# Counting edges per source beside an earlier stage of a graph network kernel, with a narrower query sum and an earlier key scatter

## The chip, the cores and the metric

The kernel runs on one core of one Trainium2 chip. The metric is device time in microseconds (us) of one execution; a median of three runs is given. Engines are written as in the profile: PE is TensorE (PEld its weight loads), DVE is VectorE, ACT is ScalarE, POOL is GpSimd, SP is SyncE, which issues most plain transfers.

## What is computed

A graph of 6,250 nodes with 128 features has 206,250 edges (src, dst), sorted by dst. Four layers follow each other: an edge MLP, a two-step SAGE layer, a graph attention layer, and a graph convolution. The change touches the SAGE and the attention layer:

```python
def _sage_conv(x, src, dst, W_l, b_l, W_r, n_nodes):
    msgs = x[src]
    summed = segment_sum(msgs, dst, num_segments=n_nodes)
    cnt = segment_sum(ones, dst, num_segments=n_nodes)
    aggr = summed / jnp.maximum(cnt, 1.0)[:, None]
    return aggr @ W_l + b_l + x @ W_r
...
# attention, 4 heads: row = src, col = dst
q_agg = segment_sum(h_q[col], row)
k_act = leaky(x @ Wk.T)
scores = k_act[row] * q_agg[col]
mx = segment_max(scores, row)[row]
ex = jnp.exp(scores - mx)
sm = segment_sum(ex, row)[row]
alpha = ex / (sm + 1e-08)
h_prime = segment_sum(alpha.mean(axis=1)[:, None] * h_proj[col], row)
```

The attention sums over src, while the edges lie sorted by dst. So the kernel sorts the edges by source itself: it counts the edges of every source, makes the first place of every source from running sums of the counts, and scatters a record per edge to its place.

## The kernel before, in words

Nodes lie as 49 tiles of 128 (A = 49), edges as 1,616 columns of 128 (T = 1616), handled in 202 units of S = 8 columns (NS = 202). A unit's edges belong to one or two tiles of targets; a small table kept in SBUF says from which to which, and every engine that needs it loads three numbers of it into registers at the start of a unit (`unit_visits`, L269). There are 250 visits for the 202 units. Stages are blocks with a barrier between them; inside one, each engine runs its own program, and semaphores order them.

**First SAGE sum** (`segment_sum`, name `sum_sage1`). Per unit, ACT stages 8 columns of indices (L573, L574), POOL issues 8 indirect gathers (L559) into one of two buffers, DVE makes one-hots of the targets (L413, L418), PE multiplies the gathered rows by them into PSUM (L448), and DVE adds the result to the sums (L402, L404). ACT may stage unit g once PE has entered unit g-1 (`unit_done`, L440). Beside it, `TileLinear` multiplies one node tile per two units (L475 to L507).

**Query sums** (`query_sums`). For each unit: DVE makes a one-hot of the targets from a row of dst read from HBM (L344), PE looks up the four query values of every edge with it (`queries`, L1614, between a zeroing matmul L1613 and a closing one L1618), DVE makes two one-hots of the source, of its high digit (49 wide, L1582) and of its low digit (128 wide, L1584), sums the three parts of the looked-up values (L1565), multiplies them into the high one-hot (L1572), and PE multiplies the low one-hot by that product into one accumulator (`products`, L1624). Each edge's row has F = 5 columns: four query values and a 1 that counts the edge. The order on an engine is written out by `skewed`: DVE does in step k the target one-hot of unit k and the rest of unit k-1, PE the lookup of unit k and the product of unit k-2. After the loop DVE splits the sums into three bf16 parts (L304 to L308), copies out the counts (L1590), PE makes running sums of them (L1630, L1631), and DVE the first place of each source and where to put its key (L1592 to L1602).

**Sort** (`sort_by_source`). POOL first scatters the key values, one indirect DMA for each of 49 tiles (L1693), then 8 indirect DMAs of records per unit (L1703). Meanwhile DVE splits the value table into parts (L304 to L308), then makes ranks in the loop (L1786 to L1797); ACT makes the one-hot of the low digit as |iota - low| in 8 activations (L1821) and 1 - that, cut at 0, in one (L1826), and copies the records (L1841, L1847). The next record buffer and rank wait until the scatters two units before have landed (`scattered`).

## Time and profile before

| | us |
|---|---|
| median of 3 runs (lowest to highest) | 14221.81 (14217.4 to 14231.29) |
| the profiled execution's own time | 14223.18 |
| its span | 14221.5 |
| PE busy, DVE busy, ACT busy, POOL busy | 7891.1, 6877.9, 4798.8, 7844.0 |

The profile page shows one execution. Each stage has its own limit, so the shares over the whole span say little; the stages are read apart, by windows of the span. A group line gives an instruction's line in the kernel, its engine, output and inputs, how often it ran, busy time and mean duration, and the idle time just before it with what ended it. In a timeline a row gives start, duration and the idle time before, where there is any.

### The profile page before, as it was taken

What the parts mean: (1) busy time and instruction counts of PE and PEld (TensorE: products, weight loads), DVE (VectorE), ACT (ScalarE), POOL (GpSimd) and SP (SyncE); (2) the same over time, 40 slices, a digit from 0 to 9 for tenths busy, and PEclk for the clock granted to TensorE, in tenths of its full rate; (3) what the DMA queues carried; (4) which work ended last, traced back from release to release, by engine and by line L of the source; (5) the groups of instructions that cost most, each with busy time, mean ns of one, the idle gap of its engine ahead of it and who ended that gap; (6) DMA issues with size and microseconds to landing.
All of it is one profiled execution on the core that took longest, in us unless ns stands there. A gap on an engine that the chain in (4) does not pass through costs nothing. (4 is left out here: it accounts for less than half of the span.)

```text
span 14221.5 us, 252461 instructions
## 1 busy us (share of the span) xinstructions
PE 7891.1 (55%) x51671; PEld 6965.8 (49%) x51873; DVE 6877.9 (48%) x20273; ACT 4798.8 (34%) x17674; POOL 7844.0 (55%) x8160
## 2 busy tenths in 40 slices
PE   5777777774444444444446785666663078444443
PEld 4666666664444334443335664555553077343333
DVE  6777777774222222222226987555553866322222
ACT  4666666662000000000001003777774066222222
POOL 3555555555777776777770004777774000677776
PEclk8888888886666666666668997666665599666666
DMA  2111111111222222222222112444448165222222
GB/s 64 51 51 51 50 50 52 49 52 48 52 52 52 52 52 56 52 52 52 52 52 53 49 49 81 126 124 125 126 125 88 16 159 144 52 52 52 52 52 57
DMA packets 909112, 950.67 MB, mean 67 GB/s; under 512 B 387359, under 2 KB 648444, under 8 KB 908796
## 3 DMA queue, kind: packets, MB, share of 16 engines
q0 software_dynamic: 260128, 534.29, 14.1%
q1 hardware_dynamic: 648924, 415.72, 12.6%
q8 instruction: 21, 0.34, 0.0%
q14 instruction: 39, 0.32, 0.0%
HBM read 813.60 MB, written 135.81 MB: 67 GB/s over the span
## 5 line engine op out<-in xcount | busy, mean ns | idle before, releaser
L559 POOL DMA_INDIRECT sum_sage_rows<-tabH,sum_sage_index_stage x3232 | 3049.3, 943 | 1170.7 <-issue 997.8
L448 PE MATMUL sum_sage_acc<-sum_sage_rows,sum_sage_onehot 128*128 128x130 f32 (+1 forms) x8000 | 1705.3, 403 | 2353.1 <-DMA sum_sage_rows<-tabH,sum_sage_index_stage 2353.1
L448 PEld LDWEIGHTS sum_sage_acc<-sum_sage_rows,sum_sage_onehot 128*128 128x128 f32 x8000 | 1602.5, 308 | 2462.2 <-issue 2460.4
L930 POOL DMA_INDIRECT mlp_ga<-tabA,mlp_index_stage x1616 | 1621.1, 1003 | 1491.1 <-ACT mlp_index_stage L1019 1031.7
L559 POOL DMA_INDIRECT sum_gcn_rows<-tabX,sum_gcn_index_stage x1616 | 1532.4, 948 | 1258.5 <-SPq L545 740.4
L1703 POOL DMA_INDIRECT sorted_edges<-sort_record,sort_rank x1616 | 1569.1, 971 | 572.7 <-issue 461.7
L418 DVE TENSOR_TENSOR sum_sage_onehot<-sum_sage_local_keys,sum_sage_iota_row 128x512 f32<-128x512 f32 x1000 | 678.9, 687 | 2235.0 <-PE sum_sage_acc L448 2218.5
L448 PE MATMUL sum_gcn_acc<-sum_gcn_rows_scaled,sum_gcn_onehot 128*128 128x128 f32 x4000 | 853.4, 403 | 1206.2 <-ACT sum_gcn_rows_scaled L581 1206.2
L448 PEld LDWEIGHTS sum_gcn_acc<-sum_gcn_rows_scaled,sum_gcn_onehot 128*128 128x128 f32 x4000 | 801.6, 308 | 1258.1 <-issue 1256.8
L581 ACT ACTIVATE sum_gcn_rows_scaled<-sum_gcn_rows,kept_one_w 128x128 f32<-128x128 f32 x1616 | 494.0, 388 | 1497.3 <-DMA sum_gcn_rows<-tabX,sum_gcn_index_stage 1497.3
L418 DVE TENSOR_TENSOR sum_gcn_onehot<-sum_gcn_local_keys,sum_gcn_iota_row 128x512 f32<-128x512 f32 x500 | 339.5, 687 | 1183.3 <-PE sum_gcn_acc L448 1176.2
L1821 ACT ACTIVATE sort_spread<-kept_iota_row,sort_less_low 128x128 f16<-128x128 f32 x1616 | 493.4, 410 | 1120.0 <-POOL sort_earlier L1689 1120.0
L448 PE MATMUL mlp_acc<-mlp_msg_weighted,mlp_onehot 128*128 128x128 f32 x4000 | 747.5, 365 | 222.2 <-DVE mlp_onehot L418 220.1
L1888 PE MATMUL sort_psV<-sort_value_query_parts,sort_target_onehot 128*128 x6000 | 688.1, 309 | 281.9 <-DVE sort_target_onehot L344 281.9
L448 PEld LDWEIGHTS mlp_acc<-mlp_msg_weighted,mlp_onehot 128*128 128x128 f32 x4000 | 699.1, 273 | 272.7 <-issue 272.3
L1888 PEld LDWEIGHTS sort_psV<-sort_value_query_parts,sort_target_onehot 128*128 128x128 bf16 x6000 | 625.1, 142 | 386.8 <-issue 375.4
L1624 PE MATMUL query_sums_acc<-query_sums_prod,query_sums_low_onehot 128*128 128x245 f32 x3232 | 760.6, 390 | 0.6 <-DVE query_sums_prod L1572 0.5
L1624 PEld LDWEIGHTS query_sums_acc<-query_sums_prod,query_sums_low_onehot 128*128 128x128 f32 x3232 | 628.6, 200 | 61.7 <-DVE query_sums_prod L1572 1.4
L448 PE MATMUL sum_attention_acc<-_attention_values_scaled,sum_attention_onehot 128*128 128x128 f32 x4768 | 560.3, 278 | 119.1 <-ACT _attention_values_scaled L681 79.4
L1024 ACT ACTIVATE mlp_squares<-mlp_psU 128x128 f32<-128x128 f32 x1616 | 420.1, 273 | 592.6 <-PE mlp_psU L1092 592.6
L681 ACT ACTIVATE _attention_values_scaled<-sum_attention_values,by_source_weightF 128x128 f32<-128x128 f32 x1616 | 483.0, 387 | 399.6 <-DMA sum_attention_values<-sorted_edges 214.0
L448 PEld LDWEIGHTS sum_attention_acc<-_attention_values_scaled,sum_attention_onehot 128*128 128x128 f32 x4768 | 541.5, 193 | 138.0 <-issue 138.0
(398 smaller groups left out, 15886.0 us busy)
## 6 DMA issues: line engine op xcount, KB each, us to landing
sum_attention_values<-sorted_edges SPq DMA_DIRECT2D x101, 1024.0 KB
mlp_target_rows<-dst_row SPq DMA_DIRECT2D x202, 256.0 KB, 3.3
sum_sage_rows<-tabH,sum_sage_index_stage POOLq DMA_INDIRECT x3232
query_sums_target_rows<-dst_row SPq DMA_DIRECT2D x202, 256.0 KB, 3.1
sort_target_rows<-dst_row SPq DMA_DIRECT2D x202, 256.0 KB
sort_source_rows<-src_row SPq DMA_DIRECT2D x202, 256.0 KB
sort_low_rows<-src_low_row SPq DMA_DIRECT2D x202, 256.0 KB
mlp_ga<-tabA,mlp_index_stage POOLq DMA_INDIRECT x1616
```

The lines of the kernel that those rows point to most:

```text
L418: dve.tensor_tensor(self.onehot[:, h * G:h * G + G, :], bcast(self.local[:, h * G:h * G + G], P), bcast_mid(self.iota[:], G), ALU.is_equal ...
L448: pe.matmul(self.acc[:, bank, 0:self.width], self.onehot[:, j, :], row(j), start=j == 0, stop=j == S - 1).then_inc(self.product_done, 1)
L559: pool.indirect_dma_start(data[:, q, j, 0:C], None, source, bass.IndirectOffsetOnAxis(ap=stage[:, q, j:j + 1], axis=0),).then_inc(landed[q ...
L581: act.activation(scaled[:, q, j, :], data[:, q, j, :], ACT.Copy, scale=scale[:, bass.ds(g * S + j, 1)]).then_inc(scaled_ready, 1)
L681: act.activation(scaled[:, b % 2, j, :], data[:, b, j, :], ACT.Copy, scale=weightF[:, bass.ds(u * S + j, 1)]).then_inc(scaled_ready, 1)
L930: pool.indirect_dma_start(ga[:, p, j, :], None, tabA, bass.IndirectOffsetOnAxis(ap=stage[:, p, j:j + 1], axis=0),).then_inc(landed[p], 16)
L1024: ins = act.activation(junk[:, layer, j, :], squares[:, q, j, :], ACT.Square, accum_out=var[:, q, layer, j:j + 1])
L1624: ins = pe.matmul(acc[:], low[:, p, j, :], prod[:, p, j, :], start=False, stop=False)
L1703: pool.indirect_dma_start(sorted_edges, bass.IndirectOffsetOnAxis(ap=rank[:, p, j:j + 1], axis=0), record[:, p, j, :], None).then_inc(scat ...
L1821: ins = act.activation(spread[:, j, :], z.iota[:], ACT.Abs, bias=less_low[:, bass.ds(u * S + j, 1)])
L1888: return pe.matmul(psV[:, e // 2, e % 2 * W:e % 2 * W + W], onehot, parts[:, bass.ds(tile, 1), i, :].rearrange("p a f -> p (a f)"), start= ...
```

## The change

Three edits. The counts per source leave the query sums: `SourceCounts` makes them beside the first SAGE sum, with f16 one-hots (low digit on ACT, high digit on DVE) and 8 more matmuls per unit on PE, called at the start of each unit's products (`meanwhile`). The query sums keep four columns instead of five, and their low one-hot is made by ACT in the two-step way of the sort stage, from an iota row in PSUM; places are worked out before the loop, and POOL scatters the keys beside the loop. In the sort stage the key load, the key scatter and the negated low digits go.

```diff
@@ Scatter.tensor
         pe.wait_ge(self.product_done, before * S + S)
         pe.sem_inc(self.unit_done, 2)
+        if meanwhile is not None:
+            meanwhile()
         with pe.Fori(before, after) as v:
...
+class SourceCounts:
...
+    def start_vector(self, dve):
+        link = Link(dve, self.links)
+        link(dve.tensor_scalar(self.tiles[:], self.z.tile_base[:], -1.0 / P, None, ALU.mult))
+        link(dve.tensor_copy(self.key[:], self.z.srcF[:]))
+        link(dve.tensor_scalar(self.digit[:], self.key[:], 7, None, ALU.arith_shift_right))
+        link(dve.tensor_copy(self.high_digit[:], self.digit[:]))
+        link(dve.tensor_scalar(self.key[:], self.key[:], P - 1, None, ALU.bitwise_and))
+        dve.tensor_scalar(self.less_low[:], self.key[:], -1.0, None, ALU.mult).then_inc(self.digits_ready, 1)
+
+    def vector(self, dve, u, p):
+        if not peeled(u):
+            dve.wait_ge(self.counted, u - 1)
+        dve.tensor_tensor(self.high[:, p, :, :], bcast(self.high_digit[:, bass.ds(u * S, S)], self.z.A),
+                          bcast_mid(self.tiles[:], S), ALU.is_equal).then_inc(self.high_ready, 1)
+
+    def scalar(self, act, u, p):
+        if opening(u):
+            act.wait_ge(self.digits_ready, 1)
+        else:
+            act.wait_ge(self.low_ready, u)
+        for j in range(S):
+            ins = act.activation(self.spread[:, j, :], self.z.iota[:], ACT.Abs, bias=self.less_low[:, bass.ds(u * S + j, 1)])
+        ins.then_inc(self.spreads, 1)
+        act.wait_ge(self.spreads, u + 1)
+        if not peeled(u):
+            act.wait_ge(self.counted, u - 1)
+        act.activation(self.low[:, p, :, :], self.spread[:], ACT.Relu, bias=self.z.ones[:, 0:1], scale=-1.0
+                       ).then_inc(self.low_ready, 1)
...
+    def tensor(self, pe, u, p):
+        pe.wait_ge(self.high_ready, u + 1)
+        pe.wait_ge(self.low_ready, u + 1)
+        for j in range(S):
+            ins = pe.matmul(self.acc[:], self.low[:, p, j, :], self.high[:, p, j, :], start=False, stop=False)
+        ins.then_inc(self.counted, 1)
...
@@ segment_sum, ACT
-                    unit_pairs(act, z.NS, z.A, (lambda i: beside.fetch(act, i), None), (indices, 0),
-                               (lambda i: beside.copy(act, i), None), (indices, 1))
+                    unit_pairs(act, z.NS, z.A, (lambda i: beside.fetch(act, i), None), (indices, 0), (low_onehots, 0),
+                               (lambda i: beside.copy(act, i), None), (indices, 1), (low_onehots, 1))
@@ query_sums
-    F = 5
+    F = 4
@@ POOL
+                pool.wait_ge(keys_in, 16)
+                pool.wait_ge(places_ready, 1)
+                pool.wait_ge(cleared, 16)
+                for a in range(A):
+                    pool.indirect_dma_start(key_start, bass.IndirectOffsetOnAxis(ap=z.key_place[:, a:a + 1], axis=0),
+                                            node_keys[:, a, :], None).then_inc(keys_placed, 16)
@@ DVE
-                def one_hots(u, p):
+                def high_onehots(u, p):
                     if not peeled(u):
-                        dve.wait_ge(used, u - 1)
                         dve.wait_ge(prod_ready, u - 1)
                     cols = bass.ds(u * S, S)
                     dve.tensor_tensor(high[:, p, :, :], bcast(z.srcHigh[:, cols], A), bcast_mid(tiles_row[:], S),
-                                      ALU.is_equal)
-                    dve.tensor_tensor(low[:, p, :, :], bcast(z.srcLow[:, cols], P), bcast_mid(z.iota[:], S),
-                                      ALU.is_equal).then_inc(onehots, 1)
+                                      ALU.is_equal).then_inc(high_ready, 1)
@@ ACT, new in this stage
+                    for j in range(S):
+                        ins = act.activation(spread[:, j, :], iota[:], ACT.Abs, bias=z.less_low[:, bass.ds(u * S + j, 1)])
...
+                    act.activation(low[:, p, :, :], spread[:], ACT.Relu, bias=z.ones[:, 0:1], scale=-1.0
+                                   ).then_inc(low_ready, 1)
@@ sort_by_source, POOL
-                pool.wait_ge(keys_in, 16)
-                for a in range(A):
-                    pool.indirect_dma_start(key_start, bass.IndirectOffsetOnAxis(ap=z.key_place[:, a:a + 1], axis=0),
-                                            node_keys[:, a, :], None).then_inc(keys_placed, 16)
```

How the instructions move is shown at three places. The first is DVE, one step in the body of the query sums' loop, before: the load of the table's numbers for the next unit (L269) comes right behind the product.

```order
L1582 TENSOR_TENSOR query_sums_high_onehot<-sorting_srcHigh,query_sums_tiles_row 128x392
L1584 REGISTER_ALU
L1584 TENSOR_TENSOR query_sums_low_onehot<-sorting_srcLow,kept_iota_row 128x1024
L1565 TENSOR_REDUCE query_sums_rows<-query_sums_psQ 128x8x4
L1572 TENSOR_TENSOR query_sums_prod<-query_sums_high_onehot,query_sums_rows 128x1960
L269 ISA
L269 TENSOR_LOAD kept_dst_visits
```

The same step of the changed kernel:

```order
L1684 TENSOR_TENSOR query_sums_high_onehot<-sorting_srcHigh,query_sums_tiles_row 128x392
L1668 TENSOR_REDUCE query_sums_rows<-query_sums_psQ 128x8x4
L1675 TENSOR_TENSOR query_sums_prod<-query_sums_high_onehot,query_sums_rows 128x1568
L269 ISA
L269 TENSOR_LOAD kept_dst_visits
```

The low one-hot is gone from DVE, the product is a fifth narrower, and the load of the table stands where it stood. The second place is PE in the loop of the first SAGE sum of the changed kernel, at the start of a unit (`sum_sage_counts` is the counts' accumulator in PSUM):

```order
L269 TENSOR_LOAD kept_dst_visits
L269 ISA x6
L440 ISA
L561 REGISTER_ALU
L564 MATMUL sum_sage_counts<-sum_sage_high_onehot,sum_sage_low_onehot 128x49 x8
L444 UNCONDITIONAL_BRANCH
```

The eight count matmuls come behind the wait for the products of the unit before (L440; the release of ACT at L441 prints no row) and ahead of the unit's loop of visits (L444). The third place is POOL, from the end of the query sums to the sort's first scatters, before:

```order
L1535 AFFINE_SELECT query_sums_below<-kept_ones 128x128
L1537 MEMSET query_sums_nothing 128x6464
...
L1689 AFFINE_SELECT sort_earlier<-kept_ones 128x128
L1693 DMA key_start<-sort_node_keys,sorting_key_place 213120x4 x49
L1703 DMA sorted_edges<-sort_record,sort_rank 206848x133 x16
```

and in the changed kernel:

```order
L1620 MEMSET query_sums_nothing 128x6464
L1625 DMA key_start<-query_sums_node_keys,sorting_key_place 213120x4 x49
...
L1790 AFFINE_SELECT sort_earlier<-kept_ones 128x128
L1800 DMA sorted_edges<-sort_record,sort_rank 206848x133 x16
```

The 49 key scatters stand in the query sums, and the sort's POOL program begins with the records.

## Rows read from the trace of the kernel before

**Rows 1.** Windows view, query sums' loop: length, each engine's busy time, clock, DMA share, GB/s
```profile
7599.95:8677.90 1077.95, 859.96 (x5636) 721.20 (x5636) 964.14 (x1308) 0.00 (x0) 0.00 (x0) 0.96 0.17 49
```

**Rows 2.** Groups by line and shape, 7480 to 8720 us, DVE
```profile
L1572 DVE TENSOR_TENSOR query_sums_prod<-query_sums_high_onehot,query_sums_rows 128x1960 f32<-128x1960 f32 x202 | 444.4, 2200 | 6.9
L1584 DVE TENSOR_TENSOR query_sums_low_onehot<-sorting_srcLow,kept_iota_row 128x1024 f32<-128x1024 f32 x202 | 246.1, 1218 | 0.0
```

**Rows 3.** Timeline, one step of the query sums' loop and the borders beside it
```profile
7621.14 2.20 DVE L1572 TENSOR_TENSOR query_sums_prod<-query_sums_high_onehot,query_sums_rows 128x1960 f32<-128x1960 f32 x1
...
7623.43 0.62 DVE L344 TENSOR_SCALAR query_sums_target_onehot<-query_sums_target_rows,kept_node_col 128x512 bf16<-128x512 int16 x2
7623.96 0.56 DVE L1582 TENSOR_TENSOR query_sums_high_onehot<-sorting_srcHigh,query_sums_tiles_row 128x392 f32<-128x392 f32 x1
...
7624.41 3.57 PE L1624 MATMUL query_sums_acc<-query_sums_prod,query_sums_low_onehot 128*128 128x245 f32 x16
7624.44 1.22 DVE L1584 TENSOR_TENSOR query_sums_low_onehot<-sorting_srcLow,kept_iota_row 128x1024 f32<-128x1024 f32 x1
7625.57 0.25 DVE L1565 TENSOR_REDUCE query_sums_rows<-query_sums_psQ 128x32 f32<-128x96 f32 x1
7625.85 2.20 DVE L1572 TENSOR_TENSOR query_sums_prod<-query_sums_high_onehot,query_sums_rows 128x1960 f32<-128x1960 f32 x1
...
7627.81 0.20 PE L1613 MATMUL query_sums_psQ<-kept_zero_wide,kept_zero 128*128 128x96 bf16 x1
7628.61 0.62 DVE L344 TENSOR_SCALAR query_sums_target_onehot<-query_sums_target_rows,kept_node_col 128x512 bf16<-128x512 int16 x2 [0.56 <-issue]
```

**Rows 4.** Timeline of DVE in the sort's loop, the same lookup behind a short instruction
```profile
9985.24 0.16 DVE L1797 TENSOR_TENSOR sort_rank<-sort_base,sort_within 128x4 int32<-128x4 f32 x1
...
9987.50 0.61 DVE L344 TENSOR_SCALAR sort_target_onehot<-sort_target_rows,kept_node_col 128x512 bf16<-128x512 int16 x2 [2.10 <-issue]
```

**Rows 5.** Timeline of ACT, the sort's low one-hot of one unit
```profile
8685.29 2.44 ACT L1821 ACTIVATE sort_spread<-kept_iota_row,sort_less_low 128x128 f16<-128x128 f32 x8 [1120.03 <-POOL sort_earlier L1689]
8687.77 1.15 ACT L1826 ACTIVATE sort_low<-sort_spread,kept_ones 128x1024 f16<-128x1024 f16 x1
```

**Rows 6.** Groups of POOL's gathers: first SAGE sum; last sum (12200 to 14150 us); edge MLP
```profile
L559 POOL DMA_INDIRECT sum_sage_rows<-tabH,sum_sage_index_stage x1616 | 1524.5, 943 | 612.7 <-issue 488.0 <-SPq L545 92.1 <-ACT sum_sage_index_stage L574 32.6
...
L559 POOL DMA_INDIRECT sum_gcn_rows<-tabX,sum_gcn_index_stage x1542 | 1455.0, 944 | 495.9 <-issue 495.9
...
L930 POOL DMA_INDIRECT mlp_ga<-tabA,mlp_index_stage x1616 | 1621.1, 1003 | 1491.1 <-ACT mlp_index_stage L1019 1031.7
```

**Rows 7.** Timeline, start of the first SAGE sum, and one digit operation of the query sums
```profile
3348.08 0.29 DVE L386 COPY sum_sage_iota_row<-kept_iota_row 128x128 f32<-128x128 f32 x1
...
3352.58 0.94 POOL L559 DMA_INDIRECT sum_sage_rows<-tabH,sum_sage_index_stage  x1 [0.30 <-issue]
...
3368.76 0.19 ACT L574 ACTIVATE sum_sage_index_stage<-kept_srcI 128x8 int32 x1
...
3372.55 0.94 POOL L559 DMA_INDIRECT sum_sage_rows<-tabH,sum_sage_index_stage  x1 [0.30 <-issue]
...
7575.63 1.00 DVE L1552 CAST sorting_srcHigh<-query_sums_digit_i 128x1616 f32<-128x1616 int32 x1
```

**Rows 8.** Timeline, end of the query sums and start of the sort
```profile
8680.27 0.20 DVE L1590 COPY query_sums_counts<-query_sums_sums 128x49 f32<-128x49 f32 x1
...
8683.04 0.19 DVE L1602 CAST sorting_key_place<-query_sums_spare 128x49 int32<-128x49 f32 x1
...
8695.28 1.87 POOL L1693 DMA_INDIRECT key_start<-sort_node_keys,sorting_key_place  x1 [0.31 <-issue]
...
8744.25 1.24 ACT L1847 ACTIVATE sort_record<-sort_psV 128x264 f32<-128x264 f32 x4
...
8757.63 0.96 POOL L1703 DMA_INDIRECT sorted_edges<-sort_record,sort_rank  x1 [0.30 <-issue]
```

**Rows 9.** Waits, 8750 to 9050 us: who waited for whom, total us, times, longest
```profile
DVE sort_rank L1797 <- DMA sorted_edges<-sort_record,sort_rank: 11.3, 4, 7.4
```

More of the change, by code:

```diff
@@ L617, in _ @@
                 scatter.finish_vector(dve)
+                if counts is not None:
+                    counts.finish_vector(dve)
             @block.tensor
@@ L621, in _ @@
                 scatter.start_tensor(pe)
+                if counts is not None:
+                    counts.start_tensor(pe)
                 def products(g, q):
@@ L628, in wait_row @@
                             pe.wait_ge(landed[q], parity_count(g, q) * S)
-                    scatter.tensor(pe, g * S, g * 4, lambda j: scaled[:, q, j, :], wait_row)
+                    scatter.tensor(pe, g * S, g * 4, lambda j: scaled[:, q, j, :], wait_row,
+                                   (lambda: counts.tensor(pe, g, q)) if counts is not None else None)
                 if beside is None:
@@ L634, in _ @@
                                (lambda i: beside.product(pe, i), None), (products, 1))
+                if counts is not None:
+                    counts.finish_tensor(pe)
 def in_rounds(eng, body, count, n):
@@ L1528, in _ @@
             def _(pool):
-                pool.memset(rows[:], 1.0).then_inc(rows_set, 1)
+                pool.affine_select(out=below[:], in_=z.ones[:], compare_op=ALU.is_gt, fill=0.0, base=0,
+                                   pattern=[[1, P]], channel_multiplier=-1).then_inc(consts, 1)
                 pool.iota(tiles_row[:], [[1, A]], base=0, channel_multiplier=0,
@@ L1604, in _ @@
             @block.tensor
             def _(pe):
+                pe.wait_ge(consts, 1)
+                pe.matmul(ps[:, 0, :], below[:], z.counts[:], start=True, stop=True)
+                pe.matmul(ps[:, 1, :], z.ones[:], z.counts[:], start=True, stop=True).then_inc(prefix_ready, 1)
                 pe.matmul(acc[:], z.zero16[:, 0:P], z.zero_wide[:, 0:A * F], start=True, stop=False)
@@ L1628, in _, with sort_by_source @@
                           ).then_inc(acc_ready, 1)
-                pe.wait_ge(counts_ready, 1)
-                pe.matmul(ps[:, 0, :], below[:], counts[:], start=True, stop=True)
-                pe.matmul(ps[:, 1, :], z.ones[:], counts[:], start=True, stop=True).then_inc(prefix_ready, 1)
-def sort_by_source(nc, z, tabK, tabV, key_start, sorted_edges):
+def sort_by_source(nc, z, tabV, sorted_edges):
     A, NS, H, W, B = z.A, z.NS, 4, C + 4, 4
```

120 lines of the change are left out of this document (77 added, 43 removed).

## The prediction

> **What bounds the kernel now.** The kernel is a chain of stages with barriers, so I read windows first, to see which stages the change touches and which engine fills each. In the query sums' loop DVE is busy 964 of 1078 us, PE 860, ACT and POOL not at all [rows 1]. That is 1077.95/202 = 5.34 us per unit, and DVE is the engine to follow. The groups then say what DVE does there: product 2.20 us and low one-hot 1.22 us, 202 times each [rows 2]. Durations are not the path, though: the timeline of one step gives the spacing of starts [rows 3]. The target one-hots start at 7623.43, the high one-hot 0.53 later, the low one-hot 0.48 later, the reduction 1.13 later, the product 0.28 later, and the next unit's target one-hots 2.76 after that. Sum 5.18, or 4.71 in the other half of the loop's body, where the last interval is 2.29 (7621.14 to 7623.43).
>
> The first SAGE sum is another kind of stage: POOL issues 1,616 gathers at 943 ns with about 0.30 us of issue between them (488.0 us in all), and the idle time beyond that is mostly from before the stage [rows 6]. POOL alone sets its pace there, about 1.245 x 8 = 9.96 us per unit.
>
> **The query sums' loop.** ACT takes the low one-hot. On DVE that removes the interval from its start to the reduction's, 1.13 us [rows 3] and not its 1.22 us duration, since neighbours overlap. It is on the path in each of 202 units: 202 x 1.13 = 228.3 us.
>
> The product shrinks from 1,960 to 1,568 elements. From 2.20 us for 1,960 and 1.22 us for 1,024 [rows 2] an element costs (2.20-1.22)/936 = 1.05 ns, so 0.41 us less, 1.79 us. Is that on the path? The next target one-hots start 2.29 us behind the product's start, or 2.76 at the loop's border, where 0.56 us is marked as issue [rows 3]. In the sort's loop the same lookup stands behind an instruction of 0.16 us, and starts 2.26 us behind its start [rows 4]. So the interval is not the product's duration: behind the last instruction of a step the sequencer loads the table's numbers, and that takes about 2.26 us in both places. The shorter product ends earlier and DVE then waits. I take 0 in the body, and 0.41 us at some three places without a lookup behind them: 1.2 us. If the product were the path, the gain would be 202 x 0.41 = 83 us more; that end is kept for a rival.
>
> The Trainium skill's page DMA: Bandwidth & Descriptors, section Latency and other measured facts, gives a `tensor_load` a floor of about 600 ns. Taken as the whole cost it would fit under a product of 1.79 us, and the 83 us would be gained; the row of 2.26 us behind a short instruction speaks against that.
>
> Does another engine take over at the new steps of 5.34-1.13 = 4.21 us on average, 3.58 at the least (4.71-1.13)? PE's product starts 0.98 us behind the step's start and the next zeroing matmul comes 3.40 us later (7624.41 to 7627.81) [rows 3]. Its 16 records take 3.57 us; if they go with the columns, a fifth less is 0.71 us, so PE is free 0.98+3.40-0.71 = 3.67 us into a step, and its next product starts at 3.58+0.98 = 4.56 at the earliest. The 0.89 us between have to hold the zeroing matmul of 0.20 and the lookup, which starts behind the first half of DVE's 0.62: little room, but room. ACT's pair takes 2.48 us from start to start and 1.15 us [rows 5], with a handover some 3.7 us per unit, and it may run a unit ahead through two buffers. That is below 4.21 but above the shortest step, so I count 0, and price the other case as a rival.
>
> **End of the query sums.** Counts and places no longer follow the last product: from the counts' copy to the end of the key places is 8683.23-8680.27 = 3.0 us [rows 8], gained. Before the loop the same small operations lie under the wait for the first row of dst. Cost 0.
>
> **Key scatter.** In the sort POOL's first record goes at 8757.63, directly behind the keys, while the first records were being copied from 8744.25 on [rows 8]. So at most 12.5 us are gained at the head. What a later start costs is read where others wait for POOL: DVE's ranks waited 11.3 us in four times for scatters to land, up to 9050 us [rows 9]. I take 11.3, between 0 and 12.5. The 49 scatters now stand beside the query sums' loop, where POOL is idle for 1078 us [rows 1]; at 0.96 to 1.87 us each [rows 8] and 0.30 of issue they end after some 80 us. Cost 0 on POOL.
>
> The Trainium skill's page SBUF — State Buffer, section Who interferes with whom, says that a DVE instruction with two SBUF inputs contends with a GpSimd instruction that reads SBUF, and that the loser is blocked for the whole of it. That speaks against putting the scatter beside DVE's busiest loop; here the row of 1.87 us shows POOL as the one held up. What it would be for DVE is a rival below.
>
> **First SAGE sum.** Added per unit: ACT 3.63 us (as in [rows 5]), DVE one high one-hot of 0.56 us [rows 3], PE eight small matmuls, under 1 us. POOL's period is 9.96 us, so all of it must only keep clear of one deadline: ACT's staging of the next indices. It runs at 3368.76 and the gathers that need it go at 3372.55 [rows 7], so 3.6 us are left behind its end. ACT's order is indices, then low one-hots, and the release that ACT waits for comes once per unit. The low one-hots are done about 4.2 us behind it, the next release comes at 10 us: ACT is free in time. Cost 0 in the loop.
>
> At the start there is a price. ACT's second staging stands behind the first low one-hots, which need the digits from DVE. DVE reaches them at 3348.4; one short and five long operations of 1.00 us [rows 7], some 1.03 apart, end at about 3353.8. Then 3.63 us on ACT, about 0.9 for the two copies behind: the second unit's gathers go at 3358.3 in place of 3352.58 [rows 7]. Cost 5.7 us, once; with 0.5 us for closing and copying the counts, 6.2 us.
>
> POOL's issue itself: 943 ns here, 944 in the last sum, where ACT scales 8 tiles per unit, which is the nearest to the new load, and 1003 in the edge MLP [rows 6]. I take 1 ns x 1616 = 1.6 us; the far end is 60 ns, 97 us.
>
> **Sum**, against the profiled execution's own 14223.2 us: -228.3 -1.2 -3.0 -11.3 +6.2 +1.6 = -236.0, so 13987.2. The median of the runs shown is 1.4 us below that execution: **13986 us**, 1.7% faster. By the rule on `tensor_load` it would be 13903.
>
> **Rivals.**
> - *A. The narrower product counts as well.* For it: the 2.29 us interval is only 0.09 above the product's 2.20 [rows 3]. Against: 2.26 behind an instruction of 0.16 [rows 4]. Then 83 us less, **13903**. Chance 0.11.
> - *B. ACT or PE becomes the limit of the query sums.* For it: ACT's 3.7 us stand close to steps of 3.58 and 4.21. Against: the buffers even out short and long steps. With 4.5 us per unit (about 0.8 more than the rows of ACT give) it is 0.3 x 202 = 60 us more, **14046**. It begins above 4.21 us. Chance 0.15.
> - *C. The key scatter holds up DVE.* 49 times 0.96 us if DVE lost every meeting, 47 us, **14033**. Against: beside the keys in the sort it is POOL that shows 1.87. Chance 0.06.
> - *D. Slower: the low one-hots make ACT late for the indices.* If their last step waited for counts that PE makes only a unit later, ACT would be stuck at each release, and POOL would stand until the rows have landed, been multiplied and released: roughly 3.0 us landing, 3.8 us products, 0.4 us staging, 7 us x 202 = 1,450 us more, **15,440**. It beats the gain of 236 us once staging comes 3.6+236/202 = 4.8 us behind the release. Against: `counted` is asked for u-1, two units back, and those counts are made before the release of this unit's staging. Chance 0.02.
> - *E. The loop does not shorten*, since DVE waits for something else that the low one-hot hid; then about 14215, no change. Nothing in the rows shows such a wait (idle before the reduction 0). Chance 0.01.
>
> **Numbers.** The forecast has 0.65. Its own spread is the head of the sort (0 to 12.5 us), the start of the SAGE sum, code loading in changed loops, and part of POOL's 97 us: 13960 to 14025. The range of 8 in 10 takes in B and C and stops short of A's full value: 13930 to 14055. About 0.2% (28 us) is what a measurement of this kernel can tell from no change. Faster by more than that: 0.65+0.11+0.15+0.06 = 0.97. Within: 0.01. Slower: 0.02.
>
> **What would show it.** Right: the query sums' loop takes about 850 us, with DVE's product near 1.79 us, no low one-hot on DVE, and idle marked as issue before the target one-hots risen to about 0.4 us in the body and 0.9 at the border; the interval from product to target one-hots still 2.27 and 2.73. The first SAGE sum is 6 to 8 us longer, its second unit's gathers some 6 us late, POOL's mean still near 943 ns. POOL's first record scatter comes right behind the first record copy, and the ranks' wait for scatters is nearly gone. Wrong: an interval near 1.8 us (A); DVE waiting for PE's products, or PE for ACT's low one-hots (B); DVE instructions stretched in the loop's first 80 us (C); idle time on POOL released by ACT's staging in the SAGE sum (D).

## The result, and the profile after the change

The changed kernel takes **13994.32 us** (median of 3 runs, 13992.04 to 14014.11) against 14221.81 before: ratio 0.9843, 95% interval 0.9821 to 0.9865. The profiled execution has a span of 13990.3 us.

Where it went, from the first instruction of one stage to the first of the next, in the two profiled executions:

| stage | before, us | after, us | difference |
|---|---|---|---|
| up to the first SAGE sum (entry, edge MLP) | 3341.3 | 3346.4 | +5.1 |
| first SAGE sum | 2056.3 | 2062.6 | +6.3 |
| hidden layer, second sum, tables | 2176.0 | 2176.5 | +0.5 |
| query sums | 1110.5 | 880.6 | -229.9 |
| sort | 2221.8 | 2207.6 | -14.2 |
| all behind it | 3315.7 | 3316.7 | +1.0 |

Only the second, the fourth and the fifth have changed code. They give -237.8 us together, and the unchanged stages +6.6. The edge MLP, with the same code, took 3201.6 to 3217.6 us in the programs of this study that keep its code, so the +5.1 can't be put down to the change.

The query sums' loop in the windows view (core, length, then busy time and instructions of PE, PEld, DVE, ACT and POOL, clock, DMA share, GB/s), from the first target one-hots to the last matmul as in [rows 1]:

```profile
7611.80:8462.64 850.84, 732.75 (x5636) 661.74 (x5636) 647.62 (x1106) 661.86 (x1792) 67.92 (x49) 0.96 0.21 62
```

The loop lost 227.1 us and DVE 316.5 us of busy time. DVE is no longer nearly full: 648 of 851 us, with PE at 733 and ACT at 662. The groups say what it does with the rest (line, engine, operation, shapes, count, busy us, mean ns, idle time before them and its releasers):

```profile
L1675 DVE TENSOR_TENSOR query_sums_prod<-query_sums_high_onehot,query_sums_rows 128x1568 f32<-128x1568 f32 x202 | 362.2, 1793 | 22.9 <-PE query_sums_acc L1731 16.6
L1702 ACT ACTIVATE query_sums_low_onehot<-query_sums_low_spread,kept_ones 128x1024 f32<-128x1024 f16 x202 | 232.1, 1149 | 170.8 <-PE query_sums_acc L1731 167.0
L344 DVE TENSOR_SCALAR query_sums_target_onehot<-query_sums_target_rows,kept_node_col 128x512 bf16<-128x512 int16 x500 | 155.7, 353 | 186.1 <-issue 155.2 <-PE query_sums_psQ L1720 21.6 <-DMA query_sums_target_rows<-dst_row 9.2
L1684 DVE TENSOR_TENSOR query_sums_high_onehot<-sorting_srcHigh,query_sums_tiles_row 128x392 f32<-128x392 f32 x202 | 112.9, 559 | 0.0
```

The product is 1.79 us as forecast, against 2.20 [rows 2], and 155.2 us are now issue in front of the target one-hots. ACT waits 167.0 us for PE, so it has time to spare. Two steps in the timeline of DVE:

```profile
7698.94 1.79 DVE L1675 TENSOR_TENSOR query_sums_prod<-query_sums_high_onehot,query_sums_rows 128x1568 f32<-128x1568 f32 x1
7701.21 0.61 DVE L344 TENSOR_SCALAR query_sums_target_onehot<-query_sums_target_rows,kept_node_col 128x512 bf16<-128x512 int16 x2 [0.48 <-issue]
7701.74 0.56 DVE L1684 TENSOR_TENSOR query_sums_high_onehot<-sorting_srcHigh,query_sums_tiles_row 128x392 f32<-128x392 f32 x1
7702.22 0.25 DVE L1668 TENSOR_REDUCE query_sums_rows<-query_sums_psQ 128x32 f32<-128x96 f32 x1
7702.50 1.79 DVE L1675 TENSOR_TENSOR query_sums_prod<-query_sums_high_onehot,query_sums_rows 128x1568 f32<-128x1568 f32 x1
7705.35 0.61 DVE L344 TENSOR_SCALAR query_sums_target_onehot<-query_sums_target_rows,kept_node_col 128x512 bf16<-128x512 int16 x2 [1.06 <-issue]
```

From product to target one-hots it is 2.27 us in the body, as in [rows 3] (2.29), although the product is 0.41 shorter. At the loop's border it is 2.85, which is *more* than the 2.76 of [rows 3]. Over all steps the medians are 2.26 in the body (2.27 before) and 2.86 at the border (2.72 before).

The start of the first SAGE sum, in the timeline of POOL, DVE and ACT, against [rows 7]:

```profile
3357.55 1.77 POOL L626 DMA_INDIRECT sum_sage_rows<-tabH,sum_sage_index_stage  x1 [0.30 <-issue]
...
3358.20 1.00 DVE L535 TENSOR_SCALAR sum_sage_source_less_low<-sum_sage_source_key 128x1616 f32<-128x1616 int32 x1
...
3363.02 0.20 ACT L641 ACTIVATE sum_sage_index_stage<-kept_srcI 128x8 int32<-128x8 int32 x1
...
3364.00 0.94 POOL L626 DMA_INDIRECT sum_sage_rows<-tabH,sum_sage_index_stage  x1 [4.69 <-ACT sum_sage_index_stage L641]
```

The second unit's gathers start 16.31 us behind the first's in place of 9.98. Later units keep the pace of before: 10.13 us apart on average in both kernels, most of them 9.98 to 9.99 and some 14 of 200 at 11.8 to 11.9. Of the 6.33 us, 4.4 (4.69 less the usual 0.30) are POOL waiting for the staging, and the rest are three gathers of the first unit, 1.24, 1.77 and 1.77 us in place of 0.94, while DVE ran its five operations of 1.00 us.

The head of the sort, in the timeline of ACT and POOL and in the groups of DVE and POOL:

```profile
8521.84 1.24 ACT L1941 ACTIVATE sort_record<-sort_psV 128x264 f32<-128x264 f32 x4
...
8523.41 0.98 POOL L1800 DMA_INDIRECT sorted_edges<-sort_record,sort_rank  x1 [56.74 <-ACT sort_record L1941]
...
L1625 POOL DMA_INDIRECT key_start<-query_sums_node_keys,sorting_key_place x49 | 68.4, 1396 | 25.6 <-issue 14.6 <-DMA key_start<-query_sums_nothing 11.0
L1891 DVE TENSOR_TENSOR sort_rank<-sort_base,sort_within 128x4 int32<-128x4 f32 x404 | 65.5, 162 | 14.0
```

The first record scatter goes 1.57 us behind the start of the copies, in place of 13.38 [rows 8], and the ranks' wait for scatters of 11.3 us [rows 9] is gone: no DMA ends any idle time of theirs. The keys' scatters take 1396 ns on average, up to 2.55, beside the query sums' loop.

### The profile page after: what moved, and what is told of

Its sections match the earlier page's. It is cut to its first block and busy times, and to the rows that moved or that the text cites. A ratio compares the mean times of both kernels' runs of the same rounds, so it can differ in the third digit from the quotient of the medians.

```text
span 13990.3 us, 263898 instructions
## 1 busy us (share of the span) xinstructions
PE 7837.9 (56%) x53289; PEld 6963.6 (50%) x53491; DVE 6671.4 (48%) x20279; ACT 6172.0 (44%) x21310; POOL 7858.3 (56%) x8159
## 5 line engine op out<-in xcount | busy, mean ns | idle before, releaser
L641 ACT ACTIVATE sum_sage_index_stage<-kept_srcI 128x8 int32 (+1 forms) x404 | 81.0, 200 | 1518.2 <-PEq L441 1518.2
L1731 PE MATMUL query_sums_acc<-query_sums_prod,query_sums_low_onehot 128*128 128x196 f32 x3232 | 612.5, 345 | 0.0
L1186 PE MATMUL mlp_psH<-mlp_w_centred,mlp_zT 128*128 128x128 f32 x3232 | 491.2, 302 | 189.4 <-DVE mlp_zT L1065 182.9
```

The lines of the kernel that those rows point to most:

```text
L641: act.activation(stage[:, q, :], index[:, bass.ds(g * S, S)], ACT.Copy).then_inc(staged, 1)
L1186: ins = pe.matmul(psH[:, q, j, :], zT[:, q, j, :], wc[:], start=False, stop=j == G - 1)
L1731: ins = pe.matmul(acc[:], low[:, p, j, :], prod[:, p, j, :], start=False, stop=False)
```

## The experiments

Twelve kernels. "Ratio" is against runs of the kernel before on the same chip. The stages' lengths come from each profiled execution. In the cuts of code, `...` stands for lines left out.

**1. The low one-hot alone.** The kernel before, with

```diff
@@ query_sums, DVE
-                    dve.tensor_tensor(low[:, p, :, :], bcast(z.srcLow[:, cols], P), bcast_mid(z.iota[:], S),
-                                      ALU.is_equal).then_inc(onehots, 1)
@@ query_sums, ACT (as in the changed kernel)
...
+                pairs(z, act, low_onehots, NS)
```

> The kernel before, with only the low one-hot of the query sums' loop moved to ACT: five columns, counts, places and keys stay where they were. Theory 1 (as predicted: 1.13 us per unit on DVE's path, nothing else takes over): 202 x 1.13 = 228 us less than the kernel before, about 13993. Theory 2 (PE takes over when the columns stay at 245): in the changed kernel PE's products of 196 columns start 0.165 us apart, 16 per unit, 2.64 us, and 0.95 us lie between one unit's last and the next one's first; at 245 columns that is 3.30 + 0.95 = 4.25 us at least in the short steps, which are 3.57 now, so up to 0.68 x 101 = 69 us of the gain are lost: 160 us less, about 14062.

Measured: **13967.24 us**, ratio 0.9819 (0.9803 to 0.9836). The query sums went from 1110.5 to 867.2 us, 243.4 us less: more than Theory 1 said, and far from Theory 2. Both expectations missed the same thing. It stands in a group of the kernel before that the prediction did not read:

```profile
L1582 DVE TENSOR_TENSOR query_sums_high_onehot<-sorting_srcHigh,query_sums_tiles_row 128x392 f32<-128x392 f32 x202 | 113.9, 564 | 21.1 <-PE query_sums_acc L1624 21.1
```

The one-hots of a unit waited for PE's `used`, because the low one-hot overwrites what PE reads. That wait went to ACT together with the low one-hot, and here as in the changed kernel the same group has 0.0 us idle. The product, later in the step, has a wait for `used` of its own, and some of the time comes back there: 2.6 us of waiting for PE here, 16.6 in the changed kernel.

With one of the three edits this kernel is as fast as the changed one or faster (13967 against 13994 us; the intervals overlap). Its query sums are 13.4 us shorter than the changed kernel's, and the interval from product to target one-hots explains the size: 2.495 us on average here and 2.561 there, 13 us in 201 steps, at a *wider* product. What sets that interval follows in runs 2 to 4 and 7.

**2 and 3. The width of the product,** the changed kernel with DVE's part alone widened, and with DVE's and PE's:

```diff
@@ DVE alone: twelve columns of zeros more, PE multiplies 196 as before
+        WIDE = A + 12
...
-        prod = m.sb("prod", [P, 2, S, A * F])
+        prod = m.sb("prod", [P, 2, S, WIDE * F])
...
@@ both
-    F = 4
+    F = 5
```

> The changed kernel, with DVE's product alone widened to 61 x 4 x 8 = 1,952 elements (12 columns of zeros more per group; PE still multiplies 196). Theory 1 (the table's numbers, not the product, set the interval to the next target one-hots): product 2.19 us, intervals still 2.28 to 2.29 in the body and 2.72 to 2.86 at the border, time within 5 us of the changed kernel. Rival A (the product's duration is on the path): 0.4 x 202 = 81 us more, about 14075.

> The changed kernel with the fifth column of ones back in rows, so DVE and PE both work on 1,960 and 245 elements. Theory 1: as the changed kernel, within 5 us. Theory 2 (PE takes over): as in the run with the low one-hot alone, up to 69 us more, about 14062, with idle time of DVE before the product or the reduction released by PE.

Measured: 13991.40 us, ratio 0.9837 (0.9820 to 0.9853), and 13981.78 us, 0.9834 (0.9817 to 0.9850), query sums 879.1 and 878.0 us against 880.6. The fifth column costs nothing that these runs show, on DVE or on PE. Rival A and the rival that PE takes over are refuted for this kernel.

**4. The sequencer's work behind the product.** The changed kernel with

```diff
@@ unit_visits, in the query sums' target one-hots on DVE only
-        table[0:1, bass.ds(at, 3)], engines=[eng.engine], min_val=0, max_val=2 * top)
+        table[0:1, bass.ds(at, 3)], engines=[eng.engine], min_val=0, max_val=2 * top,
+        skip_runtime_bounds_check_because=IN_TILES if unchecked else None)
+    if unchecked:
+        least = eng.alloc_register(f"{table.name}_{nc.next_id()}")
+        eng.reg_alu(least, before, 0, ALU.max)
+        before = eng.snap(least, min_val=0, max_val=2 * top)
...
+        lookup = TargetOnehots(nc, z, m, z.dst_tiles, BF16, unchecked=True)
```

> The changed kernel, with DVE's load of the table's numbers in the query sums without its three run-time bounds assertions, one register clamp in their place. In the trace each assertion with its register work takes about 0.275 us of DVE's sequencer, 0.83 in all, ahead of the target one-hots. Theory 1 (the sequencer's work behind the product is the path): the interval from product to target one-hots falls from 2.28 to the product's 1.8 to 1.9, and from 2.86 to about 2.15, until PE is the limit (its short step of 3.59 us has about 0.15 us of waiting left): 50 to 110 us less than the changed kernel, 13885 to 13945. Rival (the sequencer's work is hidden, something else sets the interval): no change.

Measured: **13849.51 us**, ratio 0.9741 (0.9725 to 0.9757), query sums 746.7 us, 133.9 less. DVE in the timeline of that kernel:

```profile
8003.40 1.79 DVE L1680 TENSOR_TENSOR query_sums_prod<-query_sums_high_onehot,query_sums_rows 128x1568 f32<-128x1568 f32 x1
8005.33 0.62 DVE L349 TENSOR_SCALAR query_sums_target_onehot<-query_sums_target_rows,kept_node_col 128x512 bf16<-128x512 int16 x2
...
8006.62 1.79 DVE L1680 TENSOR_TENSOR query_sums_prod<-query_sums_high_onehot,query_sums_rows 128x1568 f32<-128x1568 f32 x1
8008.33 0.61 DVE L349 TENSOR_SCALAR query_sums_target_onehot<-query_sums_target_rows,kept_node_col 128x512 bf16<-128x512 int16 x2
```

The interval fell to 1.71 us in the body, now the product's own, and to 1.93 at the border. So the interval of 2.27 was the sequencer's. The sequencer's own records of this work, in the changed kernel, for DVE (count in a window of 30 us, then duration in ns: least, median, most; first and last start):

```profile
L269 DVEq FUSED_REGOPS  x25: 75/183/211, 8000.3 to 8028.0; - x25
L269 DVEq SEQ_ASSERT  x21: 23/23/23, 8001.4 to 8028.2; - x21
L269 DVEq TENSOR_LOAD <-kept_dst_visits x7: 744/745/748, 8000.4 to 8026.6; - x7
```

In the order of time they give the parts at the border, from the product's start: 0.64 us to the load of the table's three numbers, 0.75 the load, 0.89 for three assertions with their register work, 0.58 from there to the target one-hots; 2.86 in all. In the body the load starts 0.12 us behind the product's start, and the same chain ends at 2.26 to 2.27, whether the product takes 1.79 or 2.20 us. In this kernel the clamp takes 0.21 in the assertions' place. Not all of the border's 0.93 need be the assertions: it is 1.93 here and 1.83 in run 10 with the same edit in this loop, so the loop's place (run 7) has a part in it. The gain of 134 us passed the upper end of what was expected, 110 us: PE did not stop it, since its lookups had waited for DVE's target one-hots as well, 125.0 us in the changed kernel and 54.4 here.

**5. Keys back in the sort.** The changed kernel with the 49 scatters moved from `query_sums` to the head of `sort_by_source`:

```diff
@@ sort_by_source, POOL
+                for a in range(A):
+                    pool.indirect_dma_start(key_start, bass.IndirectOffsetOnAxis(ap=z.key_place[:, a:a + 1], axis=0),
+                                            node_keys[:, a, :], None).then_inc(keys_placed, 16)
...
```

> The changed kernel with the keys' 49 scatters back at the head of the sort, in front of the first record scatters, and nothing of them beside the query sums' loop. The prediction's step: the sort is 11.3 us longer than 2207.6 (12.5 at most), the ranks wait about 11 us for scatters to land again, the query sums' loop is unchanged: about 14005. Rival (the sort's length differs between programs for other reasons; with the keys at its head it took only 2212.1 in the run with the low one-hot alone): 4 to 5 us. Rival C (the scatters hold up DVE in the loop): the query sums get shorter as well, by up to 47 us.

Measured: 14013.31 us, ratio 0.9840 (0.9823 to 0.9856), which alone can't be told from the changed kernel's. The stages can: the sort takes 2221.4 us, 13.8 more, and the wait of [rows 9] is back:

```profile
L1890 DVE TENSOR_TENSOR sort_rank<-sort_base,sort_within 128x4 int32<-128x4 f32 x404 | 65.5, 162 | 24.5 <-DMA sorted_edges<-sort_record,sort_rank 10.4
```

The rival in the expectation, that the sort's length differs between programs for other reasons, is true as well and doesn't change the answer. With keys at its head the sort took 2212.1 us in run 1 and 2212.4 in run 6; without them it took 2194.2 in run 4. In these three programs the interval from the rank to the next target one-hots at the border of the sort's loop is 2.34 us (median), and in all others up to run 9 it is 2.44 to 2.45, for the same code: the effect that run 7 is about. Among programs with 2.44 the keys make 2221.4 and 2221.8 us out of 2207.6 to 2211.1, so the step is worth 10 to 14 us.

The query sums take 879.5 us, with no scatter beside them, against 880.6 with all 49: rival C costs at most about 1 us. DVE shows no loss to them, POOL does.

**6. The counts alone.** The kernel before, with `SourceCounts` beside the first SAGE sum, and nobody using the result:

> The kernel before with the counts per source made beside the first SAGE sum and used by nobody; query sums and sort as they were. Predicted: 5.7 us at the stage's start and 0.5 at its end, so the stage goes from 2056.0 to 2062.3 us, the second unit's gathers 6.3 us late, everything else unchanged: 6 to 8 us more than the kernel before, about 14230. Rival (the 202 units each pay something on ACT or PE): more than 20 us in that stage.

Measured: 14248.84 us, ratio 1.0006 (0.9995 to 1.0016). The median is 7.6 us above that of the kernel before on the same chip, as expected, but the stages are not. The second unit's gathers come 16.31 us behind the first's, exactly as in the changed kernel. The sum takes 9.7 us more, 6.3 of it there; POOL's unit takes 10.01 us in place of 9.98 in this execution (median), which is the rest. The query sums, whose code is the same, took 1129.9 us, 19.4 more, and the sort 9.3 less. The interval from product to target one-hots at the border had grown from 2.72 to 2.83 in the query sums, which is 10.6 us in all; the other 8.8 are between target and high one-hots, where DVE waited 29.1 us for PE in place of 21.1. The rival (every unit pays on ACT or PE) is refuted: the stage is far from 20 us longer.

**7. Where the loop lies.** The changed kernel with

```diff
@@ query_sums, DVE, in front of the loop
+                for _ in range(8):
+                    dve.sem_inc(shift, 1)
```

> The changed kernel with 8 idle semaphore instructions more on DVE in front of the query sums' loop, which shifts the loop in the program. In the changed kernel the table's load at the loop's head starts 0.25 us behind the instruction before it, in the kernel before and with the low one-hot alone 0.13, at the same work. Theory P (where the loop lies in the program sets this): the gap changes, to 0.13, and the interval from product to target one-hots at the border falls from 2.86 to 2.74, 0.12 x 101 = 12 us less, about 13982. Rival (the extra 0.12 comes from other engines' traffic or from the width): 0.25 stays.

Measured: 13985.62 us, ratio 0.9820 (0.9803 to 0.9836), query sums 858.4 us, 22.2 less. The border's interval is 2.61 us in its timeline:

```profile
8000.47 1.79 DVE L1675 TENSOR_TENSOR query_sums_prod<-query_sums_high_onehot,query_sums_rows 128x1568 f32<-128x1568 f32 x1
8003.08 0.62 DVE L344 TENSOR_SCALAR query_sums_target_onehot<-query_sums_target_rows,kept_node_col 128x512 bf16<-128x512 int16 x2 [0.83 <-issue]
```

Eight instructions that do nothing, outside the loop, take 0.24 us from each of its 101 passes: about 0.09 behind the jump back and 0.13 ahead of the load in the sequencer's records, with the same records of the same lengths around them. That is twice what was expected. It shows theory P, that the loop's place sets this time; one shift was tried, so how the time depends on the place stays open.

**8. ACT's margin.** The changed kernel with

```diff
@@ query_sums, ACT
-                    for j in range(S):
+                    for j in list(range(S, S + 4)) + list(range(S)):
...
```

> The changed kernel with four more spreads per unit on ACT in the query sums, written to a place that nobody reads. ACT needs 3.46 us per unit there now (eight spreads 2.17, the low one-hot 1.15, two handovers) and waits for PE the rest of 4.17. Four more at 0.26 make it 4.51. Theory (ACT is free to grow by 0.7 us per unit and then sets the pace): (4.51 - 4.17) x 202 = 69 us more than the changed kernel, about 14065, ACT without idle time before the low one-hot, and PE and DVE waiting for it. Rival (ACT has more room, or the short steps already hang on it): 0 or 200 us.

Measured: 14063.38 us, ratio 0.9891 (0.9871 to 0.9911), query sums 952.8 us, 72.2 more; the theory said 69. ACT between 7650 and 8400 us, in the groups:

```profile
L1697 ACT ACTIVATE query_sums_low_spread<-query_sums_iota_row,sorting_less_low 128x128 f16<-128x128 f32 x1976 | 527.3, 399 | 21.4
L1703 ACT ACTIVATE query_sums_low_onehot<-query_sums_low_spread,kept_ones 128x1024 f32<-128x1024 f16 x165 | 189.4, 1148 | 12.2
```

Its idle time is nearly gone: ACT is the limit at 4.51 us per unit and was not at 3.46.

**9. The staging's margin in the SAGE sum,**

```diff
@@ segment_sum, ACT, indices(g, q), behind the wait for unit_done; SourceCounts.scalar with 16 spreads
+                    if counts is not None:
+                        counts.scalar(act, g, q)
...
```

> The changed kernel with the low one-hots of the first SAGE sum between PE's release and the staging of the next indices, and sixteen spreads in place of eight: 2 x 2.44 + 1.15 = 6.0 us on ACT behind each release. Theory (rival D of the prediction: ACT's staging has 3.6 us to spare, beyond that POOL stands at every unit): 6.0 - 3.6 = 2.4 us x 200 = 480 us more, about 14475, the gap in POOL's gathers released by ACT's staging. Rival (the room is as large as a unit, since two buffers stand between): no change.

Measured: **14389.98 us**, ratio 1.0121 (1.0101 to 1.0141): slower than before. The sum takes 2465.6 us, 403.1 more. ACT and POOL in the timeline:

```profile
4017.79 0.19 ACT L643 ACTIVATE sum_sage_index_stage<-kept_srcI 128x8 int32 x1
...
4018.76 0.94 POOL L626 DMA_INDIRECT sum_sage_rows<-tabH,sum_sage_index_stage  x1 [6.38 <-ACT sum_sage_index_stage L643]
```

So late staging does stall POOL. The loss is 403.1/202 = 2.0 us per unit, so of 6.0 us about 4.0 were hidden on average, where the prediction counted 3.6. It isn't spread evenly: POOL stood at the start of 107 of the 202 units, 3.1 us in the median and 6.38 in the row shown, and not at the others; why these was not followed. What rival D gave as the cause, ACT stuck behind counts that PE makes a unit later, was not built.

**10. All assertions clamped.** The changed kernel with the edit of run 4 in `unit_visits` for every caller:

> The changed kernel with the bounds assertions of every load of table numbers, on DVE and PE and in all stages, replaced by one register clamp. The query sums' loop as in the run with the clamp there alone (133 us less). In the SAGE and GCN sums and the sort POOL's issue sets the pace, so nothing there if that theory holds. In the edge MLP DVE shows 328 us of issue before the target one-hots and is busy 2184 of 3000 us, PE 2251: between 0 (PE or others set the pace) and 202 x 2 x 0.65 = 260 us less; the attention sum up to 74 x 0.65 = 48 us. I expect 13700, between 13560 and 13850. Rival (only the query sums' loop was bound by it): 13850.

Measured: **13468.26 us**, ratio 0.9459 (0.9443 to 0.9475). Edge MLP 2907.9 us (306.8 less), query sums 748.2, sort 2150.1 (57.5 less), attention sum with the small stages around it 729.6 (36.6 less), the SAGE and GCN sums no shorter. That is below the range that was expected (13560 to 13850), in two stages. In the sort nothing was expected, since POOL's issue was taken as its pace; 57.5 us say that DVE's sequencer had part of it. The ranks now wait 306.5 us for scatters to land, so there the scatters set the pace. The MLP gained more than the upper bound of 260 us; the bound took two loads per unit at 0.65 us, and which step of that loop gave the rest was not followed. Between 200 and 2800 us PE's granted clock is 0.88 in this run and 0.86 in the changed kernel, so the clock may have a part in it. Its target one-hots in the changed kernel and in this one:

```profile
L344 DVE TENSOR_SCALAR mlp_target_onehot<-mlp_target_rows,kept_node_col 128x512 f32<-128x512 int16 x500 | 234.7, 503 | 420.8 <-issue 328.0 <-PE mlp_psU L1169 92.8
```
```profile
L348 DVE TENSOR_SCALAR mlp_target_onehot<-mlp_target_rows,kept_node_col 128x512 f32<-128x512 int16 x500 | 235.6, 504 | 277.9 <-issue 173.2 <-PE mlp_psU L1173 103.0
```

**11. Is the width still free then?** Run 1 with the edit of run 10:

> The kernel before with the low one-hot alone on ACT, and all bounds assertions replaced by the clamp; counts, places and keys where they were. Theory (with the assertions gone the product's own duration is on DVE's path): against the changed kernel with the clamps it has a product of 2.20 us in place of 1.79, so the query sums' loop is 0.4 x 202 = 80 us longer, the sort 4 to 14 us longer (keys at its head), the first SAGE sum 6 us shorter: about 13545. Rival (the width still costs nothing): 13470.

Measured: **13565.26 us**, ratio 0.9544 (0.9528 to 0.9560). The query sums take 845.4 us, 97.2 more than in run 10 (80 expected), the sort 12.8 more, the SAGE sum 11.1 less (6 expected). Timeline, and the product's group here and in run 10:

```profile
7699.44 2.20 DVE L1582 TENSOR_TENSOR query_sums_prod<-query_sums_high_onehot,query_sums_rows 128x1960 f32<-128x1960 f32 x1
7701.56 0.61 DVE L348 TENSOR_SCALAR query_sums_target_onehot<-query_sums_target_rows,kept_node_col 128x512 bf16<-128x512 int16 x2
...
L1582 DVE TENSOR_TENSOR query_sums_prod<-query_sums_high_onehot,query_sums_rows 128x1960 f32<-128x1960 f32 x202 | 444.4, 2200 | 40.6 <-PE query_sums_acc L1648 33.5
...
L1679 DVE TENSOR_TENSOR query_sums_prod<-query_sums_high_onehot,query_sums_rows 128x1568 f32<-128x1568 f32 x202 | 362.0, 1792 | 12.4 <-PE query_sums_acc L1735 5.4
```

With 1,960 elements the interval is 2.12 us in the body and at the border; with 1,568 it is 1.71 in the body and 1.83 at the border, where the sequencer is still the slower of the two. So with most of the sequencer's work out of the way a narrower product counts, 0.41 us in the body and 0.29 at the border, 69 us in 201 steps, and rival A comes true for the most part: what was worth nothing in the changed kernel is worth some 70 us here. Another 28 us are DVE's longer wait for PE before the product, 33.5 us against 5.4; PE multiplies 245 columns here and 196 in run 10, and no run parts the two widths after the clamp.

**12. The staging first.** Run 10 with the second staging ahead of the first low one-hots:

```diff
@@ segment_sum, ACT, in place of indices in the pairs
+                def staging(g, q):
+                    if counts is None or not peeled(g):
+                        indices(g, q)
+                    elif opening(g):
+                        indices(0, 0)
+                        indices(1, 1)
...
```

> The changed kernel with all bounds assertions replaced by the clamp, and the second staging of indices in front of the first low one-hots on ACT in the first SAGE sum. Theory (the 6.3 us at that sum's start are 4.7 us of POOL waiting for the staging behind the first low one-hots, and 1.6 us of gathers stretched by DVE's operations on the digits): the second unit's gathers come 11.6 us behind the first's in place of 16.3, the third unit's 10 later, the stage 4.7 us shorter; the whole about 13463. Rival (PE, which waits for the same low one-hots, holds up the third unit instead): the stage is no shorter.

Measured: **13462.86 us**, ratio 0.9468 (0.9452 to 0.9484). The second unit's gathers come 11.93 us behind the first's (16.31 in run 10), the third's 9.99 later. POOL goes straight on, and only the stretched gathers are left:

```profile
3046.28 1.77 POOL L630 DMA_INDIRECT sum_sage_rows<-tabH,sum_sage_index_stage  x1 [0.30 <-issue]
3048.35 0.95 POOL L630 DMA_INDIRECT sum_sage_rows<-tabH,sum_sage_index_stage  x1 [0.30 <-issue]
```

Those 4.4 us at the stage's start are shown, and the stage is 6.5 us shorter; in the whole time they are below what the runs can tell, and runs 10 and 12 count as equal. Both beat the kernel before by 5.3% to 5.4% and the changed kernel by some 3.8%. They do without the run-time assertions of the three loaded numbers, which are computed by the kernel itself; the clamp still enforces the lower bound of the first.

## Why the prediction was right, and where it was right by luck

The forecast was 13986 us, 13930 to 14055; measured 13994.32. That the total came within 8 us of it is in part luck: terms of 14 to 27 us that it didn't have cancel in the query sums' loop, and stages that nobody changed moved by 6.6 us. By its own steps:

- **The query sums' loop, -228.3 us.** The size of what was removed was right: 1.135 us per unit between the low one-hot's and the reduction's start. But between the first and the last product the loop lost 225.3 us by three more terms that the prediction didn't have. From the mean spacings of starts, times 201: -27.1 from target to high one-hot (0.397 to 0.262 us), of which 22 are the 24 waits for PE of run 1; +13.8 from product to target one-hots (2.492 to 2.561), which by run 7 goes with the loop's place; and +15.7 from reduction to product (0.285 to 0.362), where DVE now waits 16.6 us for PE. The sum fits because they cancel. The step that failed is the reading of "what of it lies on the path": it looked at one undisturbed step, and the 21.1 us in 24 of the 202 steps didn't show in it. The border's interval, said to stay at 2.73, came out at 2.86.
- **The narrower product, -1.2 us.** Right, and for the reason given: runs 2 and 4. The load of the table's numbers, with the sequencer's work around it, does take longer than the product. The Trainium skill's page DMA: Bandwidth & Descriptors, section Latency and other measured facts, gives a `tensor_load` a floor of about 600 ns. The load's own record is 0.75 us here, which agrees with such a floor; what decides is the 1.5 us of sequencer's work around it, more than half of it assertions.
- **The end of the query sums, -3.0.** Measured from the last product to the stage's end: 12.1 to 8.7 us, -3.4. Right.
- **The key scatter, -11.3.** The sort is 14.2 us shorter; with the keys back it is 13.8 longer, and over all programs with the same border interval the keys cost 10 to 14 (run 5). The head itself moved by 13.38-1.57 = 11.8, and the ranks' wait of 11.3 is gone. So the mechanism was right, and the size within what these runs can tell.
- **The first SAGE sum, +6.2.** 6.3. The sum was right, its parts were not: the start alone is 6.33, of which 1.9 are gathers that took longer beside DVE's long operations, which was not foreseen. The Trainium skill's page SBUF — State Buffer, section Who interferes with whom, names `cast` and `tensor_scalar` among the DVE operations that can take the port pair shared with GpSimd for their whole length; the trace agrees, with gathers of 1.77 us in place of 0.94 under just these operations. There it is POOL that is held up. Beside the query sums' loop run 5 finds nothing lost for DVE.
- **POOL's issue, +1.6.** 944 ns against 943: right.
- **The rivals.** A is refuted here, and true once the assertions are gone (run 11). B did not happen; its place and threshold on ACT were right: the limit begins near 4.2 us per unit, and ACT stays at 3.46 (run 8). C is refuted (run 5). D did not happen; that late staging stalls POOL is shown, with 4.0 us of room on average and not 3.6 (run 9). E is refuted.

## What to carry to other kernels

Before costing an edit on an engine's busiest instruction, read what its sequencer does in that time: an interval of the same length behind instructions of 0.16 and 2.20 us was the sequencer's, and cutting that work took 3.8% more off the changed kernel, more than twice what the change itself had gained. Build each edit of a change alone: here the low one-hot's move gave all of the gain (run 1), the key scatter 10 to 14 us, and the counts' move cost 6.3 us to save 3.4. Read the idle time of *every* group in the loop, since an instruction that is moved takes its waits with it. And a time saved that is hidden today is not worthless: the narrower product was worth nothing, and some 70 us after the next edit, 97 with PE's fewer columns and what else differs between runs 10 and 11.

## What was not expected of the hardware

- **A run-time bounds assertion costs about 0.28 us of the sequencer each** (run 4's records: the assertion 0.02, its register work 0.18 to 0.21, and gaps), and each load of the table has three of them here. Over the whole kernel some 526 us hung on them (13994 to 13468).
- **Where a loop lies in the program changes its time:** eight idle instructions in front of it took 22 us from 101 passes (run 7), and in run 6, where code was added only for a stage 4,000 us earlier, the same loop took 10.6 us more in the same interval. The sort's loop shows it too: 2.34 or 2.44 us at its border for the same code, some 10 us. What about the place decides this wasn't tried. So a difference of some 20 us, 0.15%, between two programs can have no cause in what they do.
- **A stage with unchanged code may differ by 16 to 19 us:** the edge softmax took 469.1 to 471.3 us in nine of the fourteen programs, and 474.8, 479.9, 484.2, 487.2 and 488.1 in five. The edge MLP took 3201.6 to 3217.6 us where its code is the same. Why is open.
